# A second attention layer in which GpSimd splits the row maxima first in its slot, and VectorE rotates and splits the first keys

## The edit

GpSimd's loop calls `split_max` first in its slot, ahead of `deviation`, `split_rest` and `rotate`. The keys of the first half of batch 0 (`FIRST_KEYS`, the second projection of the layer) are rotated and their rests taken by VectorE in a new function `first_keys`, called ahead of `fill_ones`; ScalarE's two conversions of them stay. GpSimd skips these keys, and its counts are shifted by one for the later steps (`by_pool`). The stores of the first queries and keys count on a semaphore of their own, and all twelve loads of the first two stacks are issued after both are stored.

```diff
+FIRST_KEYS = (0, 1)
...
+        def by_pool(at):
+
+            return at + 1 - (at > FIRST_KEYS[1])
...
-                spread(0, 0)
-                spread(0, 1)
+                sp.wait_ge(s["lo_done"], 1)
+                for c in range(3):
+                    sp.dma_start(parts_out[0, c], parts[c][:, 0]).then_inc(s["first_stored"], 16)
+                sp.wait_ge(s["keys_split"], 1)
+                for c in range(3):
+                    sp.dma_start(parts_out[1, c], parts[c][:, 1]).then_inc(s["first_stored"], 16)
+                sp.wait_ge(s["first_stored"], 96)
+                for side in range(2):
+                    for row, c in enumerate((Q_PARTS, K_PARTS_B)[side]):
+                        sp.dma_start(stacked[side][0][row * DB:(row + 1) * DB, :, :],
+                                     parts_out[side, c].rearrange("(h d) t -> d h t", d=DB)).then_inc(stack_loaded[0], 16)
...
-                    if at >= 2:
-                        ready((s["lo_done"], at - 1))
+                    if at == 3:
+                        ready((s["keys_split"], 1))
+                    elif at >= 2:
+                        ready((s["lo_done"], by_pool(at - 2)))
...
+                def first_keys():
+
+                    v_ = nc.vector
+                    ready(read("qk", *FIRST_KEYS))
+                    v_.tensor_tensor(swapped[:, 1], swapped[:, 1], sin[:], ALU.mult).then_inc(s["keys_turned"], 1)
+                    ready((s["keys_turned"], 1))
+                    v_.tensor_tensor(rotated[:, 1], rotated[:, 1], swapped[:, 1], ALU.add).then_inc(s["keys_rotated"], 1)
+                    ready((s["hi_done"], 2))
+                    v_.tensor_tensor(rotated[:, 1], rotated[:, 1], parts[0][:, 1], ALU.subtract).then_inc(s["keys_rest"], 1)
+                    ready((s["mid_done"], 2))
+                    v_.tensor_tensor(parts[2][:, 1], rotated[:, 1], parts[1][:, 1], ALU.subtract).then_inc(s["keys_split"], 1)
...
                     if slot == FRONT["qk"][1] + 1:
+                        first_keys()
                         fill_ones()
...
                 for slot in range(FIRST_SLOT, SLOTS):
+                    for n, f in steps_at(slot + 1, FRONT["max"]):
+                        split_max(n, f)
                     if batch_at(slot, FRONT["stats"]) is not None:
                         deviation(batch_at(slot, FRONT["stats"]))
                     for n, step in steps_at(slot - 1, FRONT["qk"]):
-                        split_rest(n, step)
+                        if (n, step) != FIRST_KEYS:
+                            split_rest(n, step)
                     for n, step in steps_at(slot, FRONT["qk"]):
                         if n + step == 0:
                             ready((s["loaded"], LOADS))
-                        rotate(n, step)
-                    for n, f in steps_at(slot + 1, FRONT["max"]):
-                        split_max(n, f)
+                        if (n, step) != FIRST_KEYS:
+                            rotate(n, step)
```

More of the change, by code:

```diff
@@ L2091, in layer_b @@
         names = ("loaded", "consts_done", "ones_done", "rows_done", "rows_stored", "rows_loaded", "stats_done", "mv_done", "var_done", "rstd_done", "xn_done", "turn_done", "rot_done",
-                 "hi_done", "rest_done", "mid_done", "lo_done", "parts_stored", "max_split", "max_stored", "rcp_done",
+                 "hi_done", "rest_done", "mid_done", "lo_done", "parts_stored", "max_split", "max_stored", "first_stored", "keys_turned", "keys_rotated", "keys_rest", "keys_split", "rcp_done",
                  "att_done")
@@ L2169, in spread @@
                     b = half % STACK_BUFS
-                    sp.wait_ge(s["lo_done"], at + 1)
+                    sp.wait_ge(s["lo_done"], by_pool(at))
                     for c in range(3):
@@ L2174, in spread @@
                         sp.wait_ge(*full("st", (half - STACK_BUFS + 1) * PAIRS_H - 1, last_unit))
-                    sp.wait_ge(s["parts_stored"], (at + 1) * 48)
+                    sp.wait_ge(s["parts_stored"], (at - 1) * 48)
                     for row, c in enumerate((Q_PARTS, K_PARTS_B)[side]):
@@ L2314, in rotate @@
                     g.tensor_tensor(swapped[:, at % 2], swapped[:, at % 2], sin[:], ALU.mult).then_inc(s["turn_done"], 1)
-                    ready((s["turn_done"], at + 1))
+                    ready((s["turn_done"], by_pool(at)))
                     g.tensor_tensor(rotated[:, at % 2], rotated[:, at % 2], swapped[:, at % 2], ALU.add).then_inc(s["rot_done"], 1)
@@ L2373, in high @@
                     at = n * 4 + step
-                    act.wait_ge(s["rot_done"], at + 1)
-                    if at >= 2:
-                        act.wait_ge(s["parts_stored"], (at - 1) * 48)
+                    act.wait_ge(*((s["keys_rotated"], 1) if (n, step) == FIRST_KEYS else (s["rot_done"], by_pool(at))))
+                    if at in (2, 3):
+                        act.wait_ge(s["first_stored"], 96)
+                    elif at >= 4:
+                        act.wait_ge(s["parts_stored"], (at - 3) * 48)
                     nc.scalar.activation(parts[0][:, at % 2], rotated[:, at % 2], ACT.Copy).then_inc(s["hi_done"], 1)
@@ L2380, in middle @@
                     at = n * 4 + step
-                    act.wait_ge(s["rest_done"], at + 1)
+                    act.wait_ge(*((s["keys_rest"], 1) if (n, step) == FIRST_KEYS else (s["rest_done"], by_pool(at))))
                     nc.scalar.activation(parts[1][:, at % 2], rotated[:, at % 2], ACT.Copy).then_inc(s["mid_done"], 1)
```

## The computation

```python
x = x + _L0_attn_a_ref(_layernorm(x), ...)     # first attention layer
x = x + _L0_ffn_ref(_layernorm(x), ...)
x = x + _L0_attn_b_ref(_layernorm(x), ...)     # second attention layer: the change
x = x + _L0_ffn_ref(_layernorm(x), ...)

def _L0_attn_b_ref(x, Wq, Wk, Wv, Wo):         # 16 heads of 16 features
    q, k, v = ((x @ W.T).reshape(B, T, H, Dh) for W in (Wq, Wk, Wv))
    q, k = _apply_rotary(q, cos, sin), _apply_rotary(k, cos, sin)
    scores = einsum('bhqd,bhkd->bhqk', q, k) * scale       # causal, -inf above the diagonal
    attn = softmax(scores)
    return einsum('bhqk,bhkd->bhqd', attn, v) ... @ Wo.T
```

## Where the time went without the edit

| what | value |
| --- | --- |
| median of 3 runs | 2665.5 us (2656.21 to 2667.6) |
| the profiled execution's own time | 2670.99 us, span 2669.2 us |
| TensorE matmuls busy | 2247.3 us (84%) |
| VectorE busy | 1565.0 us (59%) |
| ScalarE busy | 1013.9 us (38%) |
| GpSimd busy | 759.2 us (28%) |
| mean granted clock of TensorE | 0.928 |

### Profiler output for the unedited kernel

How to read it: one execution, slowest core, us unless ns; L and a number is a source line. 1 busy time by engine, 2 the same in 40 slices (tenths; PEclk the granted TensorE clock), 3 DMA queues, 4 the chain that set the end, 5 groups by cost and what they waited for, 6 DMA issues and landing times. The chain is left out here.

```text
span 2669.2 us, 49971 instructions
## 1 busy us (share of the span) xinstructions
PE 2247.3 (84%) x18702; PEld 1776.6 (67%) x18702; DVE 1565.0 (59%) x3407; ACT 1013.9 (38%) x1828; POOL 759.2 (28%) x816
## 2 busy tenths in 40 slices
PE   4469999999999999699859993788888876895998
PEld 2357888788877888577749981445444445774997
DVE  7965547464554646378745653655555526874664
ACT  0223333333333333243424441345454553342553
POOL 4360101010110101136622233333333204662222
PEclk9779999999999999889979996899999998997999
DMA  4320000000000000212345536544444407112553
GB/s 148 99 68 10 10 9 17 2 17 10 9 10 9 11 8 2 78 56 80 127 151 141 140 57 149 91 73 73 74 73 73 73 27 230 40 44 64 139 143 56
DMA packets 152489, 179.60 MB, mean 67 GB/s; under 512 B 48761, under 2 KB 138769, under 8 KB 149137
## 3 DMA queue, kind: packets, MB, share of 16 engines
q1 hardware_dynamic: 137884, 155.67, 21.9%
q0 software_dynamic: 13440, 17.90, 4.1%
q10 hardware_dynamic: 944, 2.88, 0.4%
HBM read 107.66 MB, written 68.75 MB: 66 GB/s over the span
## 5 line engine op out<-in xcount | busy, mean ns | idle before, releaser
L2249 DVE TENSOR_REDUCE b_neg_max<-bank 128x1 f32<-128x512 f32 (+2 forms) x384 | 178.7, 506 | 184.4 <-PE bank L2477 182.1
L2369 ACT ACTIVATE b_probsT<-bank 128x512 f32<-128x512 f32 x320 | 185.9, 604 | 209.8 <-PE bank L2477 198.5
L2008 PE MATMUL bank<-e_hT_hi,k_rwkv 128*128 128x512 f32 x576 | 206.9, 401 | 2.9 <-DVE e_hT_lo L1912 2.9
L1933 DVE TENSOR_TENSOR e_square<-e_relu 128x512 f32<-128x512 f32 x144 | 99.7, 693 | 148.5 <-ACT e_relu L1972 146.1
L774 POOL TENSOR_TENSOR probs<-probs,rcp 128x512 f32<-128x512 f32 x64 | 66.7, 1044 | 382.8 <-DVE rcp L642 382.8
L1972 ACT ACTIVATE e_relu<-bank,k_bias 128x512 f32<-128x512 f32 x144 | 99.1, 688 | 199.4 <-PE bank L2008 199.2
L2021 PE MATMUL bank<-v_rwkv_hi,e_hidden_lo 128*128 (+1 forms) x576 | 162.5, 282 | 0.0
L2021 PE MATMUL bank<-v_rwkv_lo,e_hidden_hi 128*128 (+1 forms) x576 | 162.1, 282 | 0.0
L2021 PE MATMUL bank<-v_rwkv_hi,e_hidden_hi 128*128 (+1 forms) x576 | 161.8, 281 | 0.0
L621 DVE TENSOR_TENSOR conv_lo<-bank,conv_hi 128x512 fp32r<-128x512 f32 x64 | 44.2, 691 | 141.9 <-ACT conv_hi L791 141.9
L2477 PE MATMUL bank<-b_k_stacked,b_q_stacked 96*128 96x512 bf16 (+3 forms) x512 | 126.4, 309 | 0.0
(11 more groups left out here) (358 smaller groups left out, 6431.9 us busy)
## 6 DMA issues: line engine op xcount, KB each, us to landing
k_rwkv<-scratch_k SPq DMA_DIRECT2D x16, 2048.0 KB, 7.4
scratch_b_parts<-b_part SPq DMA_DIRECT2D x96, 128.0 KB, 1.8
b_q_stacked<-scratch_b_parts SPq DMA_DIRECT2D x96, 128.0 KB, 4.5
b_k_stacked<-scratch_b_parts SPq DMA_DIRECT2D x96, 128.0 KB, 4.4
scratch_rows<-f_hq SPq DMA_DIRECT2D x18, 516.0 KB, 8.6
e_rows<-scratch_rows SPq DMA_DIRECT2D x18, 516.0 KB, 8.4
x_tokens<-in_x_dram SPq DMA_DIRECT2D x8, 512.0 KB, 7.7
scratch_x_out<-x_tokens SPq DMA_DIRECT2D x8, 512.0 KB, 3.0
```

The costliest lines, as they stand in the source:

```text
L1933: nc.vector.tensor_tensor(sq[:, q % 2], r[:, q % 2], r[:, q % 2], ALU.mult).then_inc(s["square_done"], 1)
L2008: last = nc.tensor.matmul(data[:], ff.k_part(i % 2, a)[:, k, c * P:(c + 1) * P], hT[b][:, i % 2, k], start=n == 0, stop=n == len(steps) - 1)
L2249: last = nc.vector.tensor_reduce(neg_max[:, half % 2, t, head + e:head + e + 1], data[:, at:at + (t + 1) * P], AX_X, ALU.max, negate=True)
L2369: nc.scalar.activation(probsT[:, ring, u], fl.data("st", pair, u)[:], ACT.Exp, scale=DB ** -0.5).then_inc(fl.released("st", pair, u), 1)
```

## Timing with the edit

Faster: a run takes 1.5% less time than it did.

The changed kernel takes 2623.5 us (median, 2619.7 to 2627.8) against 2666.6 us (2656.2 to 2672.7) for the kernel before in the same comparison: 43.0 us less, a ratio of 0.985 with an interval of 0.982 to 0.988.

A forecast was written before the change was run, and what follows sets the result against it. TensorE was taken to bound the second attention layer, with long waits for split maxima and first stacked keys. Terms: 40 + 15 + 3 - 10 = 48 us off 2665.5, about 2618 us, range 2600 to 2640.

The forecast's parts named there:

- all 40.0 us would leave the path: Second attention layer: with the split first in GpSimd's slot, TensorE's 14 waits for split maxima, 40.0 us in total, disappear.
- the clock would give back some 15 us: TensorE's granted clock fell after waits for split maxima, losing 18 us in 14 halves; 15 us of it comes back.
- some 10 us would return as new waits: ScalarE's high part still stands behind the rotation and holds later exponentials: 0.7 us per half, 10 us in all.
- the way to the other side that it feared most: ScalarE's wait for rotation stalls TensorE equally for freed banks, joined loads delay first scores; only wait order changes, about 2662 us.
- the earlier keys would start the first scores 3 us sooner: Layer start: keys' split near 1635.1 instead of 1639.9; with all twelve loads behind both stores, 3 us of 4.8 count.

## Looking back

### Why the prediction was right in direction and size, and where it missed

**The main cause is GpSimd's order inside the slot.** TensorE stood 40.0 us in 14 waits for maxima whose split was queued behind a subtraction and a rotation of the next keys, although the maxima themselves had been ready long before (in one half that was read, about 7 us before TensorE came to them). Moving the split alone to the front, with nothing else changed, took 41.9 us off the kernel's time (43.0 us with the whole change) and left no such wait; the first keys on VectorE alone changed the time by a ratio of 1.0002. A split put in the middle, ahead of the rotation only, left waits of 1.28 us where there had been 3.86 us, a difference close to the rotation's 2.5 us.

**That all 40.0 us would leave the path: right.** The split fits into the time in which GpSimd had waited for ScalarE, and in the changed kernel the maxima lie split 5.3 us before TensorE asks, in the half that was read.

**That the clock would give back some 15 us: right, at 13.1 us.** From the first to the last turning of maxima into rows the same matmuls were busy 409.6 us before and 396.5 us after, at a mean granted clock of 0.95 and 0.98. That the waits did it is shown by putting them back: with the split last again and all else as changed, the clock is 0.94 in this stretch and falls to 0.50 to 0.70 behind most of the waits. With waits of only 1.28 us it stayed at full speed behind every one.

**That some 10 us would return as new waits: right in size, wrong in where.** Between the first and the last turning of maxima into rows the waits for split maxima had been 38.0 us (the first wait, 2.1 us, ends where this stretch begins). TensorE's idle time there fell by 28.0 us, so 10.0 us came back. The forecast put this down to ScalarE, standing behind the rotation, and to banks that it frees late. Banks held by the exponentials cost 1.2 us in all, so the way to the other side that it feared most, as much waiting for banks as there had been for the split, did not come about. The larger new waits are for loads: for the returning maxima 4.6 us (1.6 before), and for the stacked keys, which had cost nothing in this stretch before (us in total, times, longest):

```profile
PE bank L2500 <- DMA b_k_stacked<-scratch_b_parts: 6.8, 5, 3.1
```

ScalarE does stand behind the rotation, 1.90 us in one half that was read, but what it delays there is the rows of the maxima, and so their way through DRAM. The keys' loads meet something else. With the halves shorter, the keys' store is issued while the queries' loads still run, as these issues of the changed kernel show (start, length):

```profile
1738.62 2.69 SPq L2182 DMA_DIRECT2D b_q_stacked<-scratch_b_parts  x6
1742.84 1.31 SPq L2177 DMA_DIRECT2D scratch_b_parts<-b_part  x3
1748.45 2.69 SPq L2182 DMA_DIRECT2D b_k_stacked<-scratch_b_parts  x6
```

From the store's last issue (1744.15) to the keys' loads there are 4.3 us; with a pause between queries' loads and keys' store it had been 1.4 us, in a half of the kernel before. TensorE then waited 1.72 us for these keys. The issues show the same delay in all of the last 14 halves: the keys' store was issued at most 2.1 us behind the last of the queries' loads, and the keys' loads 2.1 to 4.3 us behind the store; before, these pauses were 1.8 to 6.6 us and 1.4 to 2.5 us. In sum, the keys' loads add 6.8 us, the returning maxima 3.0, the exponentials 1.2 and the normalised tokens 1.2 (5.7 before, 6.9 after); the waits for VectorE's maxima fell by 4.0 us (11.4 before, 7.4 after). That is 8.2 of the 10.0 us, and the other 1.8 us lie in short gaps that no row of waits names.

**That the earlier keys would start the first scores 3 us sooner: wrong, and this is the step that failed.** The keys were split 4.0 us sooner, counted from the layer's first transposition (16.75 us after it, 20.78 before), and the first score came 0.6 us later (33.93 us after it, 33.35 before). It had named joined loads that delay the first scores as part of its way to the other side, and that part came true. The forecast took the path through the keys' split for the one that ends last. What ends last is the transfer of twelve loads of 128 KB in one queue. With all twelve issued together they kept the DMA engines 0.94 busy for 14.5 us; issued apart, with the keys still split early, the keys' store stood behind the queries' loads and the first score came after 33.50 us (in a single execution). From that store's last issue to the loads that need it there were 4.5 us, against 1.4 us with no loads ahead. The Trainium skill, DMA: Bandwidth & Descriptors, section "Queues, rings and completion order", says that each DMA engine takes the descriptors of a ring in their order. These two rows agree with it.

**The sum.** Forecast were 40 + 15 - 10 = 45 us from the loop and 3 from the start. Measured were 28.0 + 13.1 = 41.1 us from the first to the last turning of maxima into rows, less 0.6 at the first scores and 3.3 at the layer's two ends and in its first half (0.55, 1.8 and 1.0): the layer, from the first load of its tokens to the first transposition of the feed-forward behind it, became 37.2 us shorter. In the first half the wait of 2.1 us for split maxima went too, but the granted clock from the first score to the first turning of maxima was lower, 0.79 against 0.90. With the split put back last it was 0.82 there, so the split's place alone doesn't account for it; what does stays open.

The medians differ by 43.0 us, 5.8 us more than the layer. Single executions scatter by as much: unchanged code ahead of the layer moved its start from 1596.9 to 1608.1 us among six kernels, and with the keys alone moved, which left the kernel's time as it was, the layer took 612.4 us where it had taken 608.3. Whether any of the 5.8 us is the change's is not shown. By the layer's 37.2 us alone the time would have been about 2629 us; that it came out at 2623.5 us, nearer to the 2618 us forecast, is luck as far as the runs show.

### What to carry to other kernels

On an engine whose operations run in the order in which they were written, look at what stands ahead of a short operation that the busiest engine waits for: five operations of 1.4 us in all cost 2.9 us per half here, because a subtraction and a rotation that were less urgent came first. Price such a wait twice, once as idle time and once as the lower clock of the matmuls behind it (13.1 us on top of 28.0 here). And before making a producer faster, ask whether its transfers can start sooner and end sooner: here the keys were ready 4.0 us sooner and the first score came no sooner, as the transfers behind the keys were the limit.

### What the hardware showed that was not expected

VectorE's operation on two SBUF operands was held up by GpSimd. In the changed kernel's first keys (start, length, engine, line):

```profile
1619.67 0.69 DVE L2250 TENSOR_TENSOR b_rotated<-bank,cos 128x512 f32<-128x512 f32 x1 [0.45 <-PE bank L2538]
...
1620.72 1.26 POOL L2345 TENSOR_TENSOR b_rotated<-b_rotated,b_swapped 128x512 f32<-128x512 f32 x1
1621.05 1.48 DVE L2258 TENSOR_TENSOR b_swapped<-b_swapped,sin 128x512 f32<-128x512 f32 x1
...
1622.56 0.69 DVE L2260 TENSOR_TENSOR b_rotated<-b_rotated,b_swapped 128x512 f32<-128x512 f32 x1
1622.72 1.54 POOL L2350 TENSOR_TENSOR b_rotated<-b_rotated,b_part 128x512 f32<-128x512 f32 x1 [0.74 <-ACT b_part L2410]
```

The multiplication by the sines took 1.48 us where the same operation took 0.69 us in the kernel with only the keys moved, when GpSimd's rotation ended 0.08 us after it began; here it ended at 1622.53, which is 0.55 us after GpSimd's rotation did (1621.98). In the kernel with the split between the subtraction and the rotation the two overlapped by 0.54 us, and it took 1.09 us. The other way round, GpSimd's subtraction took 1.54 us, begun inside an addition of VectorE, where it takes 1.15 us otherwise. The multiplication by the cosines, which reads one operand from PSUM, ran at 0.69 us beside GpSimd. The Trainium skill, SBUF — State Buffer, section "SBUF: two separate sides", says that a VectorE operation with two SBUF inputs and a GpSimd operation that reads SBUF take a shared pair of ports in turn, and that whichever starts first holds it for its whole instruction. The rows agree: 1.48 us is about the 0.93 us until GpSimd's end and the 0.55 us after it.
